# Turning the softmax reciprocals instead of the attention output in a fused graph-attention and attention block

**Trace summary.** One profiled execution on the slowest core, in us unless ns is written; L12 is line 12 of the kernel. 1 busy time (PEld: TensorE's weight loads), 2 busy tenths in 40 slices (PEclk: granted clock), 3 DMA queues, 4 the chain that ended last, 5 costly groups with the idle time before them and its releaser, 6 DMA issues. The chain is left out here.

```text
span 1191.7 us, 21897 instructions
## 1 busy us (share of the span) xinstructions
PE 1102.9 (93%) x8330; PEld 869.8 (73%) x8330; DVE 853.1 (72%) x2160; ACT 857.8 (72%) x1329; POOL 49.0 (4%) x40
## 2 busy tenths in 40 slices
PE   6989899999999999999999999999999997987874
PEld 4858678877788778877798777877788775755543
DVE  3957578776878668776888759786888767686553
ACT  1371388677967789677967789677877789678774
POOL 0000100010000100010000100010000100010000
PEclk9999999999999999999999999999999999999898
DMA  6010120003000200003000110002001110002000
GB/s 205 1 37 1 30 59 1 1 1 80 1 1 28 54 28 2 28 1 81 1 1 27 48 34 1 28 2 64 17 2 28 26 38 1 28 11 53 2 9 18
DMA packets 37541, 32.13 MB, mean 27 GB/s; under 512 B 3648, under 2 KB 30272, under 8 KB 37440
## 3 DMA queue, kind: packets, MB, share of 16 engines
q1 hardware_dynamic: 37440, 30.75, 9.3%
HBM read 13.96 MB, written 4.19 MB: 15 GB/s over the span
## 5 line engine op out<-in xcount | busy, mean ns | idle before, releaser
L1080 DVE CUSTOM_DVE_ANT_0 sm<-pscore,mask 128x1024 f32<-128x1024 f32 x256 | 313.0, 1223 | 196.8 <-PE pscore L451 105.9
L790 ACT ACTIVATE pt<-pturn 128x1024 f32<-128x1024 f32 x256 | 261.1, 1020 | 168.3 <-PE pturn L460 167.9
L460 PE MATMUL pturn<-ident,sm 128*128 128x128 f32 x2048 | 271.2, 276 | 32.8 <-ACT pt L790 31.7
L460 PEld LDWEIGHTS pturn<-ident,sm 128*128 128x128 f32 x2048 | 235.8, 142 | 82.6 <-issue 70.5
L782 ACT ACTIVATE sm<-sm,nb 128x1024 f32<-128x1024 f32 x256 | 292.7, 1144 | 0.0
L358 PE MATMUL px<-hx,pw 128*128 128x257 f32 x1024 | 239.9, 381 | 6.6 <-DVE xin L1061 4.9
L358 PEld LDWEIGHTS px<-hx,pw 128*128 128x128 f32 x1024 | 188.4, 190 | 38.8 <-DVE xin L1061 7.8
L451 PE MATMUL pscore<-kst,qst 96*128 96x512 f16 x512 | 154.8, 384 | 12.5 <-DVE mx L1080 10.3
L406 PE MATMUL px<-h2x,pw 128*128 128x129 f32 x1024 | 127.3, 276 | 3.7 <-DVE hx L917 2.5
L406 PEld LDWEIGHTS px<-h2x,pw 128*128 128x128 f32 x1024 | 122.6, 192 | 9.4 <-DVE hx L917 2.9
L474 PE MATMUL po<-pt,vs 128*32 128x256 f32 x2048 | 118.7, 384 | 1.2 <-ACT pt L790 1.2
(11 more groups left out here) (129 smaller groups left out, 1135.2 us busy)
## 6 DMA issues: line engine op xcount, KB each, us to landing
el<-in_x SPq DMA_DIRECT2D x8, 512.0 KB, 4.4
pt<-in_adj SPq DMA_DIRECT2D x1, 4096.0 KB, 15.8
xin<-in_x SPq DMA_DIRECT2D x8, 512.0 KB, 4.0
qst<-xin SPq DMA_DIRECT2D x32, 128.0 KB, 2.7
kst<-rrep SPq DMA_DIRECT2D x32, 128.0 KB, 2.6
out_y<-on SPq DMA_DIRECT2D x16, 256.0 KB, 2.3
qst<-xin SPq DMA_DIRECT2D x32, 64.0 KB, 2.2
kst<-rrep SPq DMA_DIRECT2D x32, 64.0 KB, 2.0
```

The source lines that it names most:

```text
L460: last = nc.tensor.transpose(pturn[:, jt * P:(jt + 1) * P], sm[:, n % NS, jt * P:(jt + 1) * P], ident[:, :])
L790: nc.scalar.activation(pt[:, buffer, tile_of_pair, :], pturn[:, :], ACT.Copy).then_inc(s_kept.sem, 1)
L1080: nc.vector.tensor_tensor_reduce(out=sm[:, n % NS, :], in0=pscore[:, :], in1=mask[:, n // H, :], scale=1.0, scalar=-3.0e38, op0=ALU.add, o ...
```

**Timings so far.**

| | before |
|---|---|
| median of 3 runs | 1191.09 us (1189.06 to 1191.57) |
| profiled execution | 1193.59 us, its span 1191.7 us |
| busy TensorE (PE) | 1102.9 us, 93% |
| weight loads (PEld) | 869.8 us, 73% |
| VectorE (DVE) | 853.1 us, 72% |
| ScalarE (ACT) | 857.8 us, 72% |
| GpSimd (POOL) | 49.0 us, 4% |
| granted TensorE clock, mean | 0.987 |

**Computes.**

```python
attn = softmax(where(adj == 0, -inf, q @ k.T / sqrt(32)))     # per head, 1024 x 1024
out = attn @ v                                                # 4 heads of 32, joined to 128
return out @ wo.T + bo                                        # then layernorm(x + that)
```

**Patch.** The maximum and the reciprocal of the softmax sums stay on VectorE. A third VectorE instruction now spreads the 16 reciprocals of a half over the 32 features of each head into `on`; TensorE turns that tile (4 turns), ScalarE copies it back into `on`, and VectorE multiplies `po` by it straight into `oT`, from which the projection reads. Of two rounds of 4 turns one is left, and of two ScalarE copies one. The wait for the store of the half before moves ahead from the division to the spreading. `po` is now released by VectorE's multiply in slot 20 (35 for the second half) and no longer by ScalarE's copy in slot 18 (33). For the last graph the steps from the sums to the second layer norm stand in earlier slots.

```diff
--- before.py
+++ after.py
@@ -82,10 +82,10 @@
     GROUPS = ((0, 4), (4, 6), (6, 8))
     ELU_AT, Z_AT, R2_AT, H2_AT = (20, 23, 25), (23, 26), (26, 28), (27, 29)
     GROUPS_OF_HALF = (1, 3)
-    OT_AT, ON_AT, ONT_AT, PROJ_AT = (18, 33), (20, 35), (23, 36), (28, 39)
+    DEN_AT, RDN_AT, MUL_AT, PROJ_AT = (18, 33), (20, 35), (20, 35), (28, 39)
     LN2_AT, NORM2_AT = (28, 46), (32, 49)
-    OT_LAST, ON_LAST, ONT_LAST, PROJ_LAST = (18, 34), (19, 36), (21, 36), (30, 36)
-    LN2_LAST, NORM2_LAST = (30, 36), (32, 44)
+    DEN_LAST, RDN_LAST, MUL_LAST, PROJ_LAST = (18, 32), (19, 32), (20, 33), (22, 33)
+    LN2_LAST, NORM2_LAST = (23, 33), (25, 35)
     PRODUCTS_AT = 0
     TURN_FIRST, EXP_FIRST, MAX_LATE = (1, 3, 4, 5, 6, 7, 20, 21, 22, 26, 27, 30), (0, 4, 5, 7, 8, 9, 11, 13, 18, 19, 23, 26, 28, 30), (11, 13, 16, 19)
     MASK_AT, LOADED_AT = 25, 12
@@ -228,7 +228,7 @@
         f_att1, f_zT, f_r2, f_h2 = fill("att1", NT), fill("zT", FK * NC), fill("r2", NC), fill("h2", NT // 2)
         f_hm, f_r2n, f_att2 = fill("hm", 1), fill("r2n", NC), fill("att2", NT // 2)
         f_x1T, f_qk, f_v = fill("x1T", NC), [fill("q", NC), fill("k", NC)], fill("v", NC)
-        f_on, f_onT, f_proj = fill("on", 2), fill("onT", 2), fill("proj", 2)
+        f_rdn, f_proj = fill("rdn", 2), fill("proj", 2)
 
         s_xin, s_xh = signal("s_xin", 16), signal("s_xh", 16)
         s_f2top = [signal("s_f2top1"), signal("s_f2top2")]
@@ -247,7 +247,7 @@
 
         s_score, s_max, s_go, s_nb = (signal(n, UNITS) for n in ("s_score", "s_max", "s_go", "s_nb"))
         s_den, s_turn, s_kept = (signal(n, UNITS) for n in ("s_den", "s_turn", "s_kept"))
-        s_pv, s_oT, s_dnr = signal("s_pv", NT // 2), signal("s_oT", 2), signal("s_dnr", 4)
+        s_pv, s_oT, s_dnr = signal("s_pv", NT // 2), signal("s_oT", 2), signal("s_dnr", 6)
         s_ln2, s_pow2, s_done = signal("s_ln2", 2 * LN2_ALL), signal("s_pow2", 2), signal("s_done", NT)
         s_out = signal("s_out", 32)
 
@@ -476,23 +476,16 @@
                                                 start=(jt == 0), stop=(jt == NT - 1), tile_position=(0, h * HD))
                 last.then_inc(s_pv.sem, 1)
 
-            def heads_out(b, half):
-                dst = room(f_on, b, half)
-                after(pe, s_oT, b, half + 1)
-                for t in range(TC):
-                    last = nc.tensor.transpose(dst[:, t * P:(t + 1) * P], oT[:, t * P:(t + 1) * P], ident[:, :])
-                filled(last, f_on, b, half)
-
-            def turn_divided(b, half):
-                dst = room(f_onT, b, half)
-                after(pe, f_on.done, b, half + 1)
+            def rows_of_rdn(b, half):
+                dst = room(f_rdn, b, half)
+                after(pe, s_dnr, b, 3 * half + 3)
                 for t in range(TC):
                     last = nc.tensor.transpose(dst[:, t * P:(t + 1) * P], on[:, t, :], ident[:, :])
-                filled(last, f_onT, b, half)
+                filled(last, f_rdn, b, half)
 
             def projection(b, half):
                 dst = room(f_proj, b, half)
-                after(pe, f_onT.done, b, half + 1)
+                after(pe, s_oT, b, half + 1)
                 for t in range(TC):
                     last = nc.tensor.matmul(dst[:, t * P:(t + 1) * P], oT[:, t * P:(t + 1) * P], wos[:, :],
                                             start=True, stop=True)
@@ -548,10 +541,8 @@
                 if there(h):
                     if h == 0 and u == MASK_AT:
                         turn_links()
-                for b, half in late(m, ON_AT, ON_LAST):
-                    heads_out(b, half)
-                for b, half in late(m, ONT_AT, ONT_LAST):
-                    turn_divided(b, half)
+                for b, half in late(m, RDN_AT, RDN_LAST):
+                    rows_of_rdn(b, half)
                 for b, half in late(m, PROJ_AT, PROJ_LAST):
                     projection(b, half)
                 b, n = unit(m)
@@ -775,7 +766,7 @@
 
             def exponentials(b, n):
                 if n == 0:
-                    after(act, s_dnr, b - 1, 2)
+                    after(act, s_dnr, b - 1, 1)
                 if n == UNITS // 2:
                     after(act, s_dnr, b - 1, 4)
                 after(act, s_nb, b, n + 1)
@@ -789,17 +780,10 @@
                 after(act, s_turn, b, n + 1)
                 nc.scalar.activation(pt[:, buffer, tile_of_pair, :], pturn[:, :], ACT.Copy).then_inc(s_kept.sem, 1)
 
-            def accumulated(b, half):
-                if half == 0:
-                    after(act, f_proj.full, b - 1, 2)
-                else:
-                    after(act, f_proj.full, b, 1)
-                after(act, s_pv, b, (half + 1) * TC // 2)
-                nc.scalar.activation(oT[:, :], po[:, :], ACT.Copy).then_inc(s_oT.sem, 1)
-
-            def keep_onT(b, half):
-                src = filled(f_onT, b, half)
-                nc.scalar.activation(oT[:, :], src[:, :], ACT.Copy).then_inc(f_onT.done.sem, 1)
+            def keep_rdn(b, half):
+                src = filled(f_rdn, b, half)
+                nc.scalar.activation(on[:, :, :].rearrange("p t f -> p (t f)"), src[:, :],
+                                     ACT.Copy).then_inc(f_rdn.done.sem, 1)
 
             def norm2(b, half):
                 after(act, s_ln2, b, (half + 1) * LN2_ALL)
@@ -852,10 +836,8 @@
                         high_half(t, 0, bqs)
                     if u == K_AT:
                         high_half(t, 1, bks)
-                for b, half in late(m, OT_AT, OT_LAST):
-                    accumulated(b, half)
-                for b, half in late(m, ONT_AT, ONT_LAST):
-                    keep_onT(b, half)
+                for b, half in late(m, RDN_AT, RDN_LAST):
+                    keep_rdn(b, half)
                 for b, half in late(m, NORM2_AT, NORM2_LAST):
                     norm2(b, half)
                 b, n = unit(m + 1)
@@ -1088,19 +1070,24 @@
                 part = slice(half * UNITS // 2, (half + 1) * UNITS // 2)
                 after(dve, s_den, b, (half + 1) * UNITS // 2)
                 nc.vector.tensor_scalar(rdn[:, part], den[:, part], TINY, None, ALU.max).then_inc(s_dnr.sem, 1)
-                after(dve, s_dnr, b, 2 * half + 1)
+                after(dve, s_dnr, b, 3 * half + 1)
                 nc.vector.reciprocal(rdn[:, part], rdn[:, part]).then_inc(s_dnr.sem, 1)
-
-            def divided(b, half):
-                after(dve, s_dnr, b, 2 * half + 2)
+                after(dve, s_dnr, b, 3 * half + 2)
                 if b or half:
                     after(dve, s_out, 0, 16 * (2 * b + half))
-                src = filled(f_on, b, half)
-                part = slice(half * UNITS // 2, (half + 1) * UNITS // 2)
-                nc.vector.tensor_tensor(on[:, :, :].rearrange("p t (h d) -> p t h d", h=H),
-                                        src[:, :].rearrange("p (t h d) -> p t h d", h=H, d=HD),
-                                        rdn[:, part].rearrange("p (t h) -> p t h", h=H).unsqueeze(3)
-                                        .to_broadcast([P, HALF, H, HD]), ALU.mult).then_inc(f_on.done.sem, 1)
+                nc.vector.tensor_copy(on[:, :, :].rearrange("p t (h d) -> p t h d", h=H),
+                                      rdn[:, part].rearrange("p (t h) -> p t h", h=H).unsqueeze(3)
+                                      .to_broadcast([P, HALF, H, HD])).then_inc(s_dnr.sem, 1)
+
+            def divided(b, half):
+                if half == 0:
+                    after(dve, f_proj.full, b - 1, 2)
+                else:
+                    after(dve, f_proj.full, b, 1)
+                after(dve, s_pv, b, (half + 1) * TC // 2)
+                after(dve, f_rdn.done, b, half + 1)
+                nc.vector.tensor_tensor(oT[:, :], po[:, :], on[:, :, :].rearrange("p t f -> p (t f)"),
+                                        ALU.mult).then_inc(s_oT.sem, 1)
 
             def residual2(b, half):
                 after(dve, s_bias, b, 1)
@@ -1182,9 +1169,9 @@
                         low_half(t, 1, bks)
                     if u == V_AT:
                         values(t)
-                for b, half in late(m, OT_AT, OT_LAST):
+                for b, half in late(m, DEN_AT, DEN_LAST):
                     denominators(b, half)
-                for b, half in late(m, ON_AT, ON_LAST):
+                for b, half in late(m, MUL_AT, MUL_LAST):
                     divided(b, half)
                 for b, half in late(m, PROJ_AT, PROJ_LAST):
                     residual2(b, half)
```

**Forecast.** TensorE's order was taken to set the pace in steady stretches, with nothing overlapping at the end. Savings of 6.6 - 2.0 + 2.9 = 7.5 us plus some 1 us, about 8.5 us, gave 1182.5 us, range 1174 to 1190.

**After the run.** Change in run time: -0.37%.

The changed kernel takes 1187.05 us, the median of 6 runs (1183.36 to 1188.59), against 1190.7 us for the kernel before, also the median of 6: the medians lie 3.65 us apart. The ratio on record is 0.9963 with a 95% interval of 0.9951 to 0.9974, which is 4.4 us. Its profiled execution took 1188.13 us with a span of 1186.3 us, 5.4 us shorter than the span before.

A forecast was written before the change was run, and what follows sets the result against it.

The forecast's parts named there:

- A round of 4 turns: Steady stretches, TensorE: each of 15 halves saves 0.44 us, the distance to the next group, so 6.6 us come off.
- VectorE's longer order: Steady stretches: one more VectorE instruction and a multiply waiting for turns and a copy take 2 us back, 0.15 us each.
- The path of that loss: Steady stretches: VectorE's next row maximum comes a few tenths later, and the single `pscore` delays TensorE in some halves.
- The end: Last products to projection: one multiply and hand-overs remain, 0.95 us in place of 3.89 us, so 2.9 us come off.
- the earlier steps of the last graph: Last graph: its earlier half-0 steps were claimed to save some 1 us more.
- The strongest way to the other side: All halves: VectorE's extra 0.69 us and the 0.60 us copy delay scores, 20.6 against 9.5 us, giving 1202 us; slower: 0.08.

**Why the prediction was right in direction and range, and what was mis-sized.**

The time fell from 1190.7 to 1187.05 us (ratio 0.9963, 0.9951 to 0.9974), inside the forecast range of 1174 to 1190 us, but by about half of the 8.5 us forecast. The main cause of the gain: TensorE, which paces the first six graphs, does one round of 4 turns less per half graph, worth 0.44 us each, and the last chain from products to projection is 2.92 us shorter. The main cause of its smallness: VectorE, which now spreads and multiplies, delivers other results later, and in the first six graphs this takes back 2.49 of the 5.28 us that the turns save.

- A round of 4 turns was priced at 0.44 us of TensorE, by the distance to the next group rather than its 0.60 us duration. Right: where only the removed turns lie, the stretch went from 14.91 to 14.47 us, in every run.
- VectorE's longer order was forecast to take 2.0 us back from 15 halves, 0.13 us each. This is the main mis-sized term. From the first unit to unit 8 of graph 7, 12 halves offered 5.28 us and 2.79 us arrived: 0.21 us a half was lost. With the spread cut to 128x16 the stretch shortened by another 1.07 us, with the multiply a slot later by 1.19 us, with both by 2.11 us, to 4.90 us in all; what is left is a step of 0.38 us whose cause is open.
- The path of that loss was forecast as a later row maximum and, through the single `pscore`, later scores. That is what the spread does in a first half (0.15 us). In a second half the loss, some 0.23 us in four of the six graphs, takes another path: in graph 4 the multiply waits 1.55 us for ScalarE's copy, where the division had waited 0.75 us, and behind it in VectorE's order stands a small reduction that TensorE needs for the graph layer; TensorE idled 0.54 us for it. With the multiply a slot later that idle time was gone, and the second half took 17.63 instead of 17.86 us.
- The end was forecast to shorten by 2.9 us through the shorter chain, and by some 1 us more through the earlier steps of the last graph. The gap between the last products and the projection did go from 3.89 to 0.97 us, close to the 0.95 us forecast, but the 1 us did not come on top: from the projection's start to the end the kernel is 0.6 us shorter, which is the projection's clock. The chain alone would not have done it. With the last graph's steps in their old slots the gap was 2.91 us, since the spread then waits for the store of the other half out of the same tile. So the moved slots, priced at about 1 us on top, are worth 1.9 us inside the 2.92.
- Not forecast: in graph 7, where graph work runs out, ScalarE paces units 20 to 24, and they took 14.8 us at the shortest in place of 14.0. ScalarE waits 0.62 us there for a result of VectorE that stands behind the spread, and did not wait before; with the spread cut to 128x16 it waits 0.35 us. The rest of the 0.8 us stays open.
- Not forecast: TensorE's granted clock. Six runs of the changed kernel lie between 1183.36 and 1188.59 us. In the first profile 12 us of graph 7 ran at a mean granted clock of 0.57, in a repeat at 0.86, and units 20 to 24 took 16.99 and 14.87 us with the same instructions; elsewhere the same happened the other way (12.75 against 15.35 us in the last graph). Leaving such differences out, the changes of the stretches add up to about 5.5 us: 2.8 in the first six graphs, 2.9 at the end, 0.4 and 0.3 in the last two graphs, less 0.9 in graph 7. The 0.3 is what is left of 1.95 us when the half clock of the kernel before is taken off (a round of 8 turns at 1.93 instead of 1.06 us, the products at 4.41 instead of 3.66 us). The ratio of the first measurement amounts to 4.4 us, that of a second to 6.3 us (0.9947, 0.9928 to 0.9967); the sum lies between them. Against the 8.5 us forecast, 4.6 for the halves and 3.9 for the end, 2.6 and 2.9 us came.

The strongest way to the other side, all of VectorE's 1.29 us per half on the path, did not come: 0.21 us a half was lost. VectorE waits for scores anyway (105.9 us in 106 waits before, 93.0 us in 96 after), and much of its new work falls into such time.

**What to carry to other kernels.**

Here work taken off the pacing engine was paid out at the distance between neighbouring groups, and then only as far as the engine that takes over kept its other deliveries on time. So look at what stands behind the new instruction in that engine's order, small reductions included, and move the instruction behind them: one slot gave back 1.19 us. Where a tile is reused for a new purpose, follow the wait that moves with it: here the spread inherited the store's wait, and only earlier steps in the last graph kept it off the end. When executions of one kernel differ by more than the effect, compare them milestone by milestone; a stretch of 840 us with identical instructions repeated to 0.1 us here, and showed effects of 0.15 us.

**What the hardware showed beyond that.**

The granted clock of TensorE fell from 2.4 to 1.2 GHz at the same place of graph 7 in all four profiles whose instructions are the same up to there: at the scores behind a 1.70 us wait, in a stretch where TensorE had also waited 0.51 and 0.77 us just before. It stayed down for about 3 us in three of them and about 10 us in the fourth. With 0.87 us of additional turns ahead of that wait, which made it 0.83 us, it stayed at 2.4 GHz there, in the one profile taken. With the spread cut to 128x16 the wait was 1.44 us, and in two of two profiles the clock stayed up there and fell at the next turns but one, behind a wait of 1.83 or 1.84 us for ScalarE. The profile with the additional turns has the same 1.84 us wait and no fall behind it.

The Trainium skill, "TensorE: Matmul & The Clock Gate", "What's actually happening", says that activity releases a throttle that is on by default, and that the point of the change varies from run to run. The run with the additional turns agrees with the first. The four profiles agree with the second, with mean granted clocks of 0.57 to 0.86 over 1038 to 1050 us.

What the half clock costs depends on who paces at that moment. Behind the 1.70 us wait the short ones cost nothing that these rows show (units 20 to 24 took 14.87 against 14.80 us without one), the long one 2.1 us. One equally short that fell a unit later let ScalarE wait 1.03 us for a round of turns, where it otherwise waits 0.18 us, and with it these units took 16.2 us although the spread was cut.
